# Decoder layer on one core: setup order, stack transfers and bulk loads rearranged, split parts double-buffered

**Trace summary.** How to read it: one execution, slowest core, us unless ns; L and a number is a source line. 1 busy time by engine, 2 the same in 40 slices (tenths; PEclk the granted TensorE clock), 3 DMA queues, 4 the chain that set the end, 5 groups by cost and what they waited for, 6 DMA issues and landing times. The chain is left out here.

```text
span 490.0 us, 18017 instructions
## 1 busy us (share of the span) xinstructions
PE 408.1 (83%) x5436; PEld 317.7 (65%) x5436; DVE 387.1 (79%) x1922; ACT 361.0 (74%) x961; POOL 328.6 (67%) x917
## 2 busy tenths in 40 slices
PE   1335287989999999999999999999999999878772
PEld 1223166777777777887777777777777777655440
DVE  6225134789999999998999899999999999776633
ACT  0313155789989999998999899999999987864442
POOL 6322435688888888887888788888888765652221
PEclk9999678999999999999999999999999999995755
DMA  6333624655565456555645565456555643322000
GB/s 196 79 101 92 176 67 129 169 156 137 136 168 145 131 159 184 141 136 152 177 138 136 147 181 140 133 161 174 146 136 155 178 133 90 90 68 66 29 6 12
DMA packets 81138, 63.08 MB, mean 129 GB/s; under 512 B 56530, under 2 KB 70610, under 8 KB 81042
## 3 DMA queue, kind: packets, MB, share of 16 engines
q1 hardware_dynamic: 81042, 61.92, 46.3%
HBM read 46.47 MB, written 14.88 MB: 125 GB/s over the span
## 5 line engine op out<-in xcount | busy, mean ns | idle before, releaser
L824 DVE CUSTOM_DVE_ANT_0 biased<-bank,mask_bias 128x128 bf16<-128x128 f32 x512 | 112.9, 285 | 11.4 <-PE bank L1049 11.2
L829 DVE TENSOR_REDUCE neg_max_S<-bank 128x4 f32<-128x512 f32 x128 | 85.3, 675 | 33.6 <-PE bank L1049 32.8
L549 ACT ACTIVATE probs_S<-bank 128x512 f32<-128x512 f32 x128 | 72.7, 597 | 12.6 <-PE bank L1069 12.5
L549 ACT ACTIVATE probs_X<-bank 128x512 f32<-128x512 f32 x128 | 72.7, 591 | 10.2 <-PE bank L1069 9.8
L1049 PE MATMUL bank<-stack_k_S,stack_q_S 120*128 120x128 bf16 x512 | 51.3, 226 | 16.2 <-DMA stack_k_S<-scratch_S 15.5
L1049 PEld LDWEIGHTS bank<-stack_k_S,stack_q_S 120*128 120x128 bf16 x512 | 39.4, 104 | 25.0 <-issue 16.3
L1049 PE MATMUL bank<-stack_k_X,stack_q_X 72*128 72x128 bf16 x512 | 47.0, 227 | 9.9 <-DMA stack_k_X<-scratch_X 8.8
L1069 PEld LDWEIGHTS bank<-stack_q_X,stack_k_X 74*128 74x128 bf16 x512 | 41.7, 101 | 17.0 <-issue 2.8
L1069 PE MATMUL bank<-stack_q_X,stack_k_X 74*128 74x128 bf16 x512 | 52.1, 226 | 0.0
L1066 PE MATMUL bank<-ident_bf,mask_bias 128*128 128x512 bf16 x128 | 51.3, 401 | 0.5 <-DMA stack_q_X<-neg_maxT_X 0.5
L1085 PE MATMUL bank<-probs_X,v_aug_X 128*32 128x128 f32 x1024 | 43.2, 289 | 0.0
(11 more groups left out here) (166 smaller groups left out, 1202.2 us busy)
## 6 DMA issues: line engine op xcount, KB each, us to landing
stack_q_S<-scratch_S SPq DMA_DIRECT2D x32, 288.0 KB
stack_k_S<-scratch_S SPq DMA_DIRECT2D x96, 96.0 KB
stack_q_X<-scratch_X SPq DMA_DIRECT2D x32, 288.0 KB
stack_k_X<-scratch_X SPq DMA_DIRECT2D x96, 96.0 KB
scratch_S<-qk_parts_S SPq DMA_DIRECT2D x32, 192.0 KB, 3.2
scratch_X<-qk_parts_X SPq DMA_DIRECT2D x32, 192.0 KB, 2.4
ctxT<-ctx SPq DMA_DIRECT2D x8, 256.0 KB, 3.1
mask_in<-mask SPq DMA_DIRECT2D x8, 256.0 KB, 4.1
```

The costliest lines, as they stand in the source:

```text
L549: act.activation(probs[a][:, c, :], bank_b[c % 2][:, :], ACT.Exp).then_inc(sems["exp_" + a], 1)
L824: last = dve.tensor_tensor_reduce(biased[:, c, hh, :], quarter(bank_a[c % 2], hh), mask_bias[:, b % 2, :], -1.0, -2.0 * BIG, ALU.add, ALU.min,
L829: dve.tensor_reduce(neg_max[a][:, first_head(c):first_head(c) + 2 * HC - 1:2], bank_a[c % 2][:, :].rearrange("i (h j) -> i h j", h=HC), AX ...
```

**Old kernel.**

| | us |
|---|---|
| time, median of 2 runs (490.89 to 491.55) | 491.22 |
| the profiled execution: its own time | 491.83 |
| its span in the trace | 490.0 |
| PE (TensorE matmul) busy | 408.1 (83% of the span) |
| DVE (VectorE) busy | 387.1 (79%) |
| ACT (ScalarE) busy | 361.0 (74%) |
| POOL (GpSimd) busy | 328.6 (67%) |

**Reference program.**

```python
B, S, D, H, HD, F = 32, 128, 128, 16, 8, 512
def attn_self(xn):                       # S stage
    q, k, v = heads(xn @ w_qkv + b_qkv)
    scores = einsum("bhqd,bhkd->bhqk", q, k) * HD ** -0.5 + rel_bias[h, q - k]
    return merge(softmax(scores) @ v) @ w_out + b_out
def attn_cross(xn, ctx, mask):           # X stage
    q, k, v = heads(xn @ Wq.T + bq), heads(ctx @ Wk.T + bk), heads(ctx @ Wv.T + bv)
    scores = where(mask == 0, -1e30, einsum("bhqd,bhkd->bhqk", q, k) * HD ** -0.5)
    return merge(softmax(scores) @ v) @ Wo.T + bo
def ffn(y):                              # F stage, bitlinear = quantised input x ternary weight
    return bitlinear(silu(bitlinear(y, w_gate)) * bitlinear(y, w_up), w_down)
x = x + attn_self(layernorm(x) * ln_g + ln_b)
x = x + attn_cross(layernorm(x), ctx, mask)
x = x + ffn(layernorm(x))
```

**Patch.**

- SyncE's first loads are x of two batches and the bias table; the weights, x of the next six batches and the feed-forward weights are issued by ScalarE, which then runs one small exponential and goes into its steps without waiting for all constants.
- The layer norm of batch 0 comes ahead of VectorE's split of the position bias; the sums for the output shift and for the ternary weights, and the ternary weights, move into steps 0 and 1. GpSimd clears the value tiles later.
- The bias rows of the S stack are issued by ScalarE in step 0 for slot 0, and copied within SBUF to slot 1 in step 1.
- q's scale moves from the weights into ScalarE's copy out of PSUM.
- q and k parts get two buffers, so that splitting a batch waits for the transfers of two batches earlier. k's first two parts are written a second time behind the third (`parts_again`), and each stack is loaded by one transfer of 72 rows, k's as three overlapping windows of the scratch; before, k's was loaded by three transfers of 24 rows.
- ctx and mask of a group of four batches, issued together two steps after the group's first S step, and x of batches 8 to 31 in one transfer, become one group of one array per step: ctx in turn 0, x in turn 1, mask in turn 2.

The diff, cut to its core:

```diff
-GROUP, GROUP_LAG = 4, 2
-
-ONES, POOL_CONST = 2, 17
-REL_SPLIT, V_BIAS, DVE_CONST = 6, 14, 19
+STACKS = 2
+GROUP = 4
+CTX_TURN, MASK_TURN, X_TURN = 0, 2, 1
+
+ONES, IDENT, V_AUG_S, POOL_CONST = 2, 5, 14, 17
+REL_SPLIT, SCALED, QK_BIAS, V_BIAS, DVE_CONST = 6, 7, 12, 15, 17
 ABS_SUM, MEAN_W, FFN_CONST = 1, 2, 15
 PE_SUMS, PE_CONST = 3, 5
-X_CUTS = (0, 2, 8, B)
+X_FIRST = (0, 2, 8)
 WARM, WARM_BATCHES = 4, 4
 BIASED = (0, 1, 2, 3)
-STACK_LOADS = 3 * len(REL_PAIRS) + 2
+STACK_LOADS = 2 * len(REL_PAIRS) + 2
 
...
+        def rel_rows(eng, st, lag):
+
+            if st.of("S", lag) != 0:
+                return
+            eng.wait_ge(sems["rel_out"], 16)
+            rel = scratch_rel.rearrange("o (d h) t -> o d (h t)", d=HD)
+            row = QK_ROWS
+            for q_part, k_parts in REL_PAIRS:
+                rows = slice(row, row + k_parts * HD)
+                row += k_parts * HD
+                eng.dma_start(stack_k["S"][rows, 0, :], rel[0:k_parts].rearrange("o d n -> (o d) n"))\
+                    .then_inc(sems["stack_ready0"], 16)
+                eng.dma_start(stack_q["S"][rows, 0, :],
+                              rel[PARTS + q_part].unsqueeze(0).to_broadcast([k_parts, HD, H * S]))\
+                    .then_inc(sems["stack_ready0"], 16)
...
+        def rel_copies(eng, st, lag):
...
+            if st.of("S", lag) != 1:
+                return
+            eng.wait_ge(sems["stack_ready0"], 16 * STACK_LOADS)
+            for n in range(1, STACKS):
+                for stack in (stack_k, stack_q):
+                    eng.dma_start(stack["S"][QK_ROWS:A_ROWS["S"], n, :], stack["S"][QK_ROWS:A_ROWS["S"], 0, :])\
+                        .then_inc(sems["stack_ready1"], 16)
...
-            xs = x.rearrange("b s d -> s b d")
-            def load_x(n):
-                load(x_all[:, X_CUTS[n]:X_CUTS[n + 1], :], xs[:, X_CUTS[n]:X_CUTS[n + 1], :], f"x_loaded{n}")
-
+            load(x_all[:, 0:X_FIRST[1], :], xs[:, 0:X_FIRST[1], :], "x_loaded_first0")
             load(relw[:], rel_w, "rel_loaded")
             load(relc[:], rel_const, "rel_loaded")
-            load(w_qkv["S"][:], w_self, "qkv_loaded")
             load(col[:], cols, "qkv_loaded")
-            load_x(0)
-            load(w_o["S"][:], w_out_s, "attn_loaded")
-            load(w_o["X"][:], w_out_x, "attn_loaded")
-            load(bo[:], bo_rows, "attn_loaded")
-            load(w_qkv["X"][:], w_cross, "attn_loaded")
-            load_x(1)
-            load(w_raw[:, 0:2, :], w_ffn, "ffn_loaded")
-            load(w_raw[:, 2, :], w_down, "ffn_loaded")
-
-
             sp.wait_ge(sems["dve_const"], REL_SPLIT)
             sp.dma_start(scratch_rel.rearrange("o r t -> r o t"), rel_parts[:].rearrange("r o n t -> r (o n) t"))\
...
-            sp.wait_ge(sems["rel_out"], 16)
-            rel = scratch_rel.rearrange("o (d h) t -> o d (h t)", d=HD)
-            row = QK_ROWS
-            for q_part, k_parts in REL_PAIRS:
-                rows = slice(row, row + k_parts * HD)
-                row += k_parts * HD
-                sp.dma_start(stack_k["S"][rows, :, :],
-                             rel[0:k_parts].rearrange("o d n -> (o d) n").unsqueeze(1)
-                             .to_broadcast([k_parts * HD, 2, H * S])).then_inc(sems["stack_ready"], 16)
-                for p in range(2):
-                    sp.dma_start(stack_q["S"][rows, p, :],
-                                 rel[PARTS + q_part].unsqueeze(0).to_broadcast([k_parts, HD, H * S]))\
-                        .then_inc(sems["stack_ready"], 16)
...
+            def scratch_free(a, b):
+                if b >= 2:
+                    sp.wait_ge(sems[f"stack_in_{a}{(b - 2) % STACKS}"], loaded(b - 2, 16 * 2))
...
+            def parts_again(a, st, lag):
...
+                sp.wait_ge(sems["part2_" + a], done(b))
+                scratch_free(a, b)
+                sp.dma_start(scratch[a][b % 2][2 * PARTS:].rearrange("o r t -> r o t"),
+                             qk_parts[a][:, b % 2, 1, 0:PARTS - 1, :]).then_inc(sems["parts_again_" + a], 16)
...
             def parts_out(a, st, lag):
...
                 sp.wait_ge(sems["part3_" + a], done(b))
-                if b >= 2:
-                    sp.wait_ge(sems[f"stack_in_{a}{b % 2}"], loaded(b - 2, 16 * (1 + PARTS)))
-                sp.dma_start(scratch[a][b % 2].rearrange("o r t -> r o t"),
-                             qk_parts[a][:].rearrange("r o n t -> r (o n) t"))\
+                scratch_free(a, b)
+                sp.dma_start(scratch[a][b % 2][0:2 * PARTS].rearrange("o r t -> r o t"),
+                             qk_parts[a][:, b % 2].rearrange("r o n t -> r (o n) t"))\
                     .then_inc(sems["parts_out_" + a], 16)
 
             def stack_in(a, st, lag):
...
+                sp.wait_ge(sems["parts_again_" + a], done(b, 16))
                 sp.wait_ge(sems["parts_out_" + a], done(b, 16))
-                if b >= 2:
-                    sp.wait_ge(sems["score_b_" + a], done(b - 2, CH))
-                parts = scratch[a][b % 2].rearrange("o (d h) t -> o d (h t)", d=HD)
-                sp.dma_start(stack_q[a][0:QK_ROWS, b % 2, :],
-                             parts[0:PARTS].rearrange("o d n -> (o d) n").unsqueeze(1)
-                             .to_broadcast([PARTS * HD, PARTS, H * S]))\
-                    .then_inc(sems[f"stack_in_{a}{b % 2}"], 16)
-                for n in range(PARTS):
-                    sp.dma_start(stack_k[a][PARTS * HD * n:PARTS * HD * (n + 1), b % 2, :],
-                                 parts[PARTS:].rearrange("o d n -> d o n"))\
-                        .then_inc(sems[f"stack_in_{a}{b % 2}"], 16)
+                if b >= STACKS:
+                    sp.wait_ge(sems["score_b_" + a], done(b - STACKS, CH))
+                parts = scratch[a][b % 2].rearrange("o (d h) t -> (o d) (h t)", d=HD)
+                rows = PARTS * HD
+                windows = bass.AP(parts.tensor, parts.offset + rows * H * S,
+                                  [[HD * H * S, PARTS], [H * S, rows], [1, H * S]])
+                sp.dma_start(stack_q[a][0:QK_ROWS, b % STACKS, :],
+                             parts[0:rows].unsqueeze(0).to_broadcast([PARTS, rows, H * S]))\
+                    .then_inc(sems[f"stack_in_{a}{b % STACKS}"], 16)
+                sp.dma_start(stack_k[a][0:QK_ROWS, b % STACKS, :], windows)\
+                    .then_inc(sems[f"stack_in_{a}{b % STACKS}"], 16)
...
-            def group_load(st):
-
-                n = st.of("X", GROUP_LAG)
-                if n is None or n % GROUP:
-                    return
-                batches = slice(n, n + GROUP)
-                sp.dma_start(ctxT[:, batches, :], ctx[batches].rearrange("b d s -> d b s"))\
-                    .then_inc(sems[f"ctx_loaded{n // GROUP % 2}"], 16)
-                sp.dma_start(mask_in[:, batches, :], mask[batches].rearrange("b s t -> s b t"))\
-                    .then_inc(sems[f"mask_loaded{n // GROUP % 2}"], 16)
...
+            def bulk_load(st, lag):
...
+                if turn == CTX_TURN:
+                    sp.dma_start(ctxT[:, batches, :], ctx[batches].rearrange("b d s -> d b s"))\
+                        .then_inc(sems[f"ctx_loaded{group % 2}"], 16)
+                elif turn == MASK_TURN:
+                    sp.dma_start(mask_in[:, batches, :], mask[batches].rearrange("b s t -> s b t"))\
+                        .then_inc(sems[f"mask_loaded{group % 2}"], 16)
+                elif turn == X_TURN and batches.stop + GROUP < B:
+                    batches = slice(batches.stop + GROUP, batches.stop + 2 * GROUP)
+                    sp.dma_start(x_all[:, batches, :], xs[:, batches, :])\
+                        .then_inc(sems[f"x_loaded{group % 2}"], 16)
...
-                if st.of("S", 2) == 0:
-                    load_x(2)
-                group_load(st)
                 store(st, 10)
+                parts_again("S", st, 0)
                 parts_out("S", st, 0)
+                rel_copies(sp, st, 0)
                 stack_in("X", st, 4)
                 max_in("X", st, 5)
                 stack_in("S", st, 0)
+                bulk_load(st, 0)
+                parts_again("X", st, 3)
                 parts_out("X", st, 3)
                 max_in("S", st, 1)
...
-            for t in (ident, ident_bf, ident_h):
-                const(pool.memset(t[:], 0.0))
-                const(pool.affine_select(out=t[:], in_=t[:], compare_op=ALU.not_equal, fill=1.0, base=0,
-                                         pattern=[[-1, 128]], channel_multiplier=1))
-            const(pool.memset(round16[:], ROUND16))
-            const(pool.memset(minus_round16[:], -ROUND16))
             const(pool.memset(minus_half[:], -0.5))
-            for a in "SX":
-                const(pool.memset(v_aug[a][:], 0.0))
-                const(pool.memset(v_aug[a][:, :, :, 0:4:3, HD:HD + 1], 1.0))
-                const(pool.memset(neg_max_parts[a][:], 0.0))
-            assert n == POOL_CONST
+            identity(ident)
```

(194 more changed lines are left out.)

30 lines of the change are left out of this document (16 added, 14 removed).

**Estimate beforehand.** The prediction took TensorE and VectorE, nearly always busy, to bound the full pipeline at an unchanged rate; the fill would save about 15 us with the drain unchanged, 491 - 15 = 476 us, range 468 to 485.

**After the run.** Run time went up by 48.7%.

The changed kernel takes 732.61 us (median of 11 runs, 728.64 to 733.97) against 492.56 us for the kernel before (10 runs, 489.28 to 496.99): a ratio of 1.487, with a 95% interval of 1.483 to 1.492. It is 240 us slower, where a gain of 15 us was forecast.

The account below looks back on a forecast made before the run.

Parts of the forecast that it names:

- one stack transfer in place of three for k should give another 1 to 2: In the fill: loading k's stack by one transfer instead of three brings batch 0's first scores another 1 to 2 us earlier.
- the full pipeline should keep its rate: From 110 to 410 us: arithmetic is unchanged, TensorE is busy for 289.05 of 300 us, so the rate stays.
- The prediction's way to the other side: X stacks in the full pipeline: k's second write delays each, 1 us per batch, about 508 us; slower had chance 0.04.
- The fill as a whole: Start of the kernel, where TensorE waits for transfers and setup order sets the pace: the pipeline behind moves up about 15 us.
- The first scores of batch 2: In the fill: moved ternary weights, spread bulk loads and double-buffered parts bring them near 45 us instead of 61.15.

**Why the prediction was wrong.**

**The main cause.** Each stack is read back from DRAM with 3, the number of copies or windows, as the outermost loop of the transfer, and that confines it to three DMA engines; before, q's transfers had 24 rows outermost and k's had 8. The trace does not name the engine of a piece, but 4 KB pieces of stacks are under way exactly three at a time for 73% of 200 to 400 us, against seven to thirteen, with peaks at eight and twelve, for 49% before. With nothing changed but the order of the two loops (24 outside, 3 inside), the changed kernel took 463.58 us instead of 732.61. With only the new stack loads and the second write that they need put into the kernel before, that took 729.51 us.

**The step that failed** is "one stack transfer in place of three for k should give another 1 to 2" us: the transfers were counted, and not how their rows spread over the DMA engines. The sentence on which all else stood, "the full pipeline should keep its rate", fell with it: the X stack now reached its scores 10.6 us after its issue instead of 6.3, and a step went from 12.2 to 20 us. The diff showed it: a broadcast of 3 over 24 rows with the 3 in front, where before it stood behind. The Trainium skill says so in "DMA: Bandwidth & Descriptors", in the section "Rules for kernel authors", in its row on using all 16 engines: a leading broadcast of c copies, with c under 16, confines the whole transfer to at most c engines. This case's trace agrees, with c = 3.

**The warning was read, and priced wrongly.** The prediction's way to the other side was that stacks land later because k's parts are written a second time, at 1 us for each of 32 batches, 508 us in all. The place was right: the X stack just made it in time before, and TensorE's wait for it grew from 5.4 us in all of 110 to 410 us to 5.4 us a step. The reason was not: with the second write kept and the loops turned over, the wait is 0.2 us in all. And the chance of 0.04 for slower was far too low for a stage without slack whose transfers were rewritten.

**Why a late stack costs so much.** The timeline shows a loop through SyncE's order. In its step SyncE issues the X stack, and at the end of it `max_in` for S, which waits for the maxima of S; in TensorE's order those stand behind the scores of that X stack. The next step's X stack is issued behind `max_in`. So a step cannot be shorter than the time from issue to X scores plus the way back to the next issue. Before, that was 6.3 + 5.6 us, and TensorE's own work, busy for 289 of 300 us, filled it: SyncE waited for S's maxima for 2.0 us in all of 200 to 400 us. After, it was 10.6 + 9.2 us, and SyncE waited 37.4 us for them.

The way back grew as well (medians over 200 to 400 us). From the X scores to `max_in` it takes 4.1 us instead of 2.9; TensorE, on which part of this runs, now sits idle for some 6 us a step and was granted 0.82 of its clock, between the levels of 1.2 and 2.4 GHz, instead of 1.00; how much of it is the clock was not measured by itself. From `max_in` to the next X issue it takes 5.1 us instead of 2.9, and 1.2 us of it are SyncE's wait for X's parts to land behind the S stack.

The three engines' throughput alone does not set the time: with the three engines kept for X alone, half their load, the kernel still took 724.93 us and TensorE waited 6.3 us a step; with them kept for S alone, 596.52 us. In the changed kernel itself throughput comes near, with the pieces of the two stacks under way for some 16 of a step's 20 us. The loop is read from the timelines and fits these runs, but no run moved the issues to break it, and its sum for S alone (14 us a step, 500 to 560 us) fell short of the measured 16.0 us a step.

**What was right.** The fill as a whole. With the old stack loads and without the second write, the rest of the change took 476.6 us against 492.22, 15.6 us less, where 15 us were forecast, and its first X scores start at 64.71 us instead of 80.66. The first scores of batch 2 start at 46.67 us there and at 47.38 us with the loops turned over, where 45 was forecast and 61.15 stood before. The 1 to 2 us that one transfer in place of three for k was to give in the fill did not show: the first scores of batch 0 start at 28.40 us with three transfers and at 29.76 us with one, where the kernel before had 32.55. With the loops turned over, the kernel is 13 us faster than with the old loads, at 463.58 us, and that comes behind the fill: the two traces differ by 7.7 us in span, and TensorE's waits for X stacks from 110 to 410 us by 6.0 us (0.2 against 6.2). Number and spread of the transfers and the second write changed together there, so these 13 us are not split among them.

**What to carry to other kernels.**

When a transfer is rewritten, look at its outermost dimension on both sides, not only at bytes and number of transfers: copies and windows belong inside the rows. Where an in-order queue issues a load, and later waits for a result that the consumer of that load makes or holds up, lateness can be paid in each step, as here, however idle the DMA engines are on average. Before such a load is touched, its slack is to be read from the waits that end in the stage that repeats.

**What the runs showed of the hardware that was not expected.**

The mean busy share of the DMA engines fell from 0.55 to 0.33 while the kernel came to wait for DMA: the mean over 16 engines hides three that carry the stacks. A 4 KB piece did not take longer for it, with a median of 159 ns in the changed kernel, 174 ns before and 181 ns with all loops turned over. What made a stack slow was how few of its pieces were under way at one time: its 144 pieces took 2.7 to 4.3 us from the first to the last in the run with all loops turned over, and 8.7 to 9.5 us where S stacks alone had three outermost (21 and seven bursts of 144 pieces that stand by themselves in 200 to 400 us).
